# Attention and mixture-of-experts block: chunks of row maxima spread 5 and 7 per head instead of 6

## What was changed

The number of chunks in each slot comes from a table. The first four items of a unit have five chunks (none in slot 3), the last four seven (two in slot 5); a unit has 48 as before, and the first item still begins with chunk 13. All three engines walk the chunks by the same plan.

```diff
@@ -67,16 +67,21 @@
             return m, n - before(c, j)
 
 
+COUNT = [[1, 1, 1, 0, 1, 1]] * HG + [[1, 1, 1, 1, 1, 2]] * HG
+
+
 def plan(s, k):
 
-
-    n = LEAD + SLOTS * s + k
-    nxt, n = n >= PER_UNIT, n % PER_UNIT
-
-    last = n - 2 if n >= 2 else n - 2 + PER_UNIT
-    m, i = chunk_of(last)
-    turned = m if i == WORK[m // HG] - 1 else None
-    return nxt, n, turned, nxt and n >= 2
+    first = LEAD + sum(sum(row) for row in COUNT[:s]) + sum(COUNT[s][:k])
+    found = []
+    for n in range(first, first + COUNT[s][k]):
+        nxt, n = n >= PER_UNIT, n % PER_UNIT
+
+        last = n - 2 if n >= 2 else n - 2 + PER_UNIT
+        m, i = chunk_of(last)
+        turned = m if i == WORK[m // HG] - 1 else None
+        found.append((nxt, n, turned, nxt and n >= 2))
+    return found
 
 
 
@@ -857,12 +862,12 @@
                             at, k0 = divmod(SLOTS * s + k - ago, SLOTS)
                             if at < 0 and u == 0:
                                 continue
-                            _, _, m, nxt = plan(at, k0)
-                            if m is not None and not (nxt and last):
-                                if ago == 2:
-                                    max_row(u + 1 if nxt else u, m)
-                                else:
-                                    max_copy(u + 1 if nxt else u, m)
+                            for _, _, m, nxt in plan(at, k0):
+                                if m is not None and not (nxt and last):
+                                    if ago == 2:
+                                        max_row(u + 1 if nxt else u, m)
+                                    else:
+                                        max_copy(u + 1 if nxt else u, m)
                         if (s, k) == (6, 2) and u < UNITS - 2:
                             high_weights(u + 2)
                         i = {(1, 3): 0, (2, 3): 1, (3, 3): 2, (4, 2): 3}.get((s, k))
@@ -1225,10 +1230,10 @@
                 last = u == UNITS - 1
                 for s in range(ITEMS):
                     for k in range(SLOTS):
-                        nxt, n, _, _ = plan(s, k)
-                        if not (nxt and last):
-                            m, i = chunk_of(n)
-                            row_max(u + 1 if nxt else u, m, i)
+                        for nxt, n, _, _ in plan(s, k):
+                            if not (nxt and last):
+                                m, i = chunk_of(n)
+                                row_max(u + 1 if nxt else u, m, i)
                         q = PRODUCTS.get((s, k))
                         if q is not None and not last:
                             rotate(u + 1, q, WK)
@@ -1519,12 +1524,12 @@
                     for k in range(SLOTS):
                         for kt in SCORES[c][k]:
                             score(u, c, j, kt)
-                        nxt, n, m, turn_nxt = plan(s, k)
-                        if not (nxt and last):
-                            i, kk = chunk_of(n)
-                            max_chunk(u + 1 if nxt else u, i, kk)
-                        if m is not None and not (turn_nxt and last):
-                            turn_max(u + 1 if turn_nxt else u, m)
+                        for nxt, n, m, turn_nxt in plan(s, k):
+                            if not (nxt and last):
+                                i, kk = chunk_of(n)
+                                max_chunk(u + 1 if nxt else u, i, kk)
+                            if m is not None and not (turn_nxt and last):
+                                turn_max(u + 1 if turn_nxt else u, m)
                         q = PRODUCTS.get((s, k))
                         if q is not None and not last:
                             if q == 0:
```

## What the kernel has to compute

```python
x = x + attention(layernorm(x))      # below
x = x + moe(layernorm(x))

q = concat([q_content, rope(q_rope)], -1)            # 8 + 32 features a head
k = concat([k_content, rope(k_rope)], -1)
scores = einsum('bhqd,bhkd->bhqk', q, k) * scale
scores = where(causal, scores, -inf)
out = einsum('bhqk,bhkd->bhqd', softmax(scores), v)  # the softmax subtracts each row's maximum
```

## Baseline

| | before |
|---|---|
| median time | 609.69 us |
| the profiled execution's own time | 613.96 us |
| its span in the profile | 612.2 us |
| PE busy | 518.3 us (85%) |
| VectorE (DVE) busy | 379.9 us (62%) |
| ScalarE (ACT) busy | 305.0 us (50%) |
| granted TensorE clock, mean | 0.906 |

### One profiled run, no edit

One profiled execution on the slowest core, in us unless ns is written; L12 is line 12 of the kernel. 1 busy time (PEld: TensorE's weight loads), 2 busy tenths in 40 slices (PEclk: granted clock), 3 DMA queues, 4 the chain that ended last, 5 costly groups with the idle time before them and its releaser, 6 DMA issues.

```text
span 612.2 us, 10163 instructions
## 1 busy us (share of the span) xinstructions
PE 518.3 (85%) x2770; PEld 317.4 (52%) x2770; DVE 379.9 (62%) x1083; ACT 305.0 (50%) x755; POOL 250.9 (41%) x428
## 2 busy tenths in 40 slices
PE   2998879999998999997986998899868653999991
PEld 1554445446455455453453534435337552999991
DVE  7252688688786887883776589668324540455662
ACT  2623247558467466375356536656624320565650
POOL 6332064363452452542451244754200266344541
PEclk9975599999999999998998899989877895799996
DMA  4069918537358175176065206482320014113113
GB/s 162 18 188 264 298 26 187 141 78 185 90 134 195 24 177 126 30 177 154 2 146 121 53 4 144 105 311 76 78 69 1 19 40 116 55 35 100 34 67 118
DMA packets 43446, 66.52 MB, mean 109 GB/s; under 512 B 14912, under 2 KB 27456, under 8 KB 43168
## 3 DMA queue, kind: packets, MB, share of 16 engines
q1 hardware_dynamic: 40384, 60.59, 38.4%
q0 software_dynamic: 2496, 5.15, 2.5%
q10 hardware_dynamic: 512, 0.13, 0.1%
HBM read 26.10 MB, written 16.99 MB: 70 GB/s over the span
## 4 chain that ended last, share of the span: by engine, by line
PE 62%; DVE 13%; DMA 7%; issue 6%; SPq 4%; ACT 3%; another core or an unknown queue 3%; POOL 1%; ACTq 0%; DVEq 0%; POOLq 0%
PE bank L1405 13%; PE bank L1440 11%; PE bank L1426 9%; PE bank L1645 5%; PE bank L1333 5%; DVE m L1014 4%; DVE bank L1019 3%; DMA stack<-mrow 3%; PE bank L1637 3%; SPq L441 2%; ACT probs L789 2%; PE bank L1337 2%; PE bank L1624 1%; PE bank L1629 1%
## 5 line engine op out<-in xcount | busy, mean ns | idle before, releaser
L789 ACT ACTIVATE probs<-bank 128x512 f32<-128x512 f32 (+3 forms) x384 | 171.7, 492 | 147.2 <-PE bank L1426 144.9
L1405 PE MATMUL bank<-stack 120*128 120x512 f32 (+2 forms) x384 | 153.8, 409 | 18.8 <-DVE m L1019 9.8
L1426 PE MATMUL bank<-stack 121*128 121x512 f32 (+2 forms) x384 | 152.0, 424 | 7.1 <-DMA stack<-mrow 3.2
L678 POOL TENSOR_SCALAR_AFFINE_SELECT probs<-probs 128x128 f32<-128x128 f32 x256 | 72.9, 296 | 148.4 <-ACT probs L789 145.8
L1405 PEld LDWEIGHTS bank<-stack 120*128 120x128 f32 x384 | 75.5, 197 | 103.3 <-issue 40.3
L1014 DVE TENSOR_REDUCE m<-bank 128x1 f32<-128x512 f32 x128 | 88.1, 688 | 21.2 <-PE bank L1405 19.1
L1426 PEld LDWEIGHTS bank<-stack 121*128 121x128 f32 x384 | 71.8, 194 | 53.3 <-ACT probs L789 30.2
L1019 DVE CUSTOM_DVE_ANT_0 bank<-bank,mask 128x128 f32<-128x128 f32 (+3 forms) x128 | 62.5, 506 | 38.7 <-PE bank L1405 35.8
L1440 PE MATMUL bank<-probs,vals 128*9 128x512 f32 (+3 forms) x768 | 82.9, 510 | 0.0
L1019 DVE CUSTOM_DVE_ANT_0 bank<-bank,mask,m 128x128 f32<-128x128 f32 (+3 forms) x128 | 71.1, 555 | 14.9 <-PE bank L1405 6.5
L1259 DVE TENSOR_TENSOR hid<-bank,sg 128x352 f32<-128x352 f32 x46 | 24.1, 524 | 45.8 <-ACT sg L906 39.8
(11 more groups left out here) (173 smaller groups left out, 730.4 us busy)
## 6 DMA issues: line engine op xcount, KB each, us to landing
stack<-rot_kh SPq DMA_DIRECT2D x64, 128.0 KB, 2.4
stack<-rot_qh SPq DMA_DIRECT2D x64, 128.0 KB, 2.4
stack<-content SPq DMA_DIRECT2D x16, 384.0 KB
stack<-rot_kl SPq DMA_DIRECT2D x32, 128.0 KB, 2.4
content<-probs SPq DMA_DIRECT2D x8, 512.0 KB, 5.5
stack<-rot_ql SPq DMA_DIRECT2D x32, 128.0 KB, 2.4
gu_in<-gate_up SPq DMA_DIRECT2D x8, 352.0 KB, 4.0
slot_x<-empty SPq DMA_DIRECT2D x4, 520.0 KB, 4.5
```

The lines of the kernel that those rows point to most:

```text
L678: pool.affine_select(out=tri_p, in_=tri_p, compare_op=ALU.is_ge, fill=0.0, base=0, pattern=[[1, P]], channel_multiplier=-1).then_inc(maske ...
L789: act.activation(probs[c][:, j, p_off(c, kt):p_off(c, kt) + width], ST[(before(c, j) + kt) % len(ST)][:, at:at + width], ACT.Exp, scale=SC ...
L1405: pe.matmul(MX[n % len(MX)][:, 0:width], qs[p][0:QK, j, q0:q0 + P], ks[p][0:QK, j, k0:k0 + width], start=True, stop=True).then_inc(mx_done, 1)
L1426: pe.matmul(ST[n % len(ST)][:, 0:width], ks[p][0:QK + 1, j, P * kt:P * kt + P], qs[p][0:QK + 1, j, q0:q0 + width], start=True, stop=True). ...
```

## Measured

New time over old: 1.0246, so slower.

The changed kernel took 622.77 us (median of 10 runs, 620.70 to 625.74) against 608.59 us for the kernel before, timed beside it: the ratio is 1.0246, 95% interval 1.0216 to 1.0275, so it is slower by about 15 us.

A forecast was written before the change was run, and what follows sets the result against it. TensorE was taken as packed in the attention units, VectorE and ScalarE close behind. 8 x (1.4 - 1.4 + 0.3) + 8 x 1.0, about 10 us, less perhaps 0.4 us a unit, gave +7 us: 616 us, between 605 and 627.

The forecast's parts named there:

- The last row would be turned two slots later: End of each attention unit: the eighth item's row is turned in slot 2 of the seventh item, not 0; TensorE waits.
- That wait would be 1.0 us a unit: Before the eighth item's scores: DMA issued about 276.1, scores due about 277.2, so TensorE waits some 1.0 us per unit.
- The first half of a unit would give back 1.4 us: First four items, TensorE the limit: 4 x 0.35 = 1.4 us shorter; VectorE's relief gives perhaps 0.4 us a unit more.
- The second half would grow by 1.4 us: Last four items: TensorE gains 1.4 us, VectorE 2.6 us; VectorE's limits, above all slot 5's pair, add 0.3 us a unit.
- The other side: First half held by VectorE, row in time: units end about 1 us earlier, 602 us; faster by over 1% given 0.15.

## Afterwards

### Why the prediction was right in direction and wrong in size

The main cause of the loss is the last row of maxima of each unit: its transpose moved two slots later, and its DMA no longer lands before the eighth item's scores. The loss is larger than forecast because in two units the late row also fell behind two fills, transfers of some 500 KB that set the experts' slots to empty. With that row alone copied and sent about 1.1 us sooner by ScalarE, the changed kernel fell from 622.77 to 613.72 us, and its ratio to the kernel before from 1.0246 to 1.0040. By the medians that is 9.1 us; by the ratios, which compare runs on the same chip, 0.0206 x 609 = 12.5 of the 15 us.

- *The last row would be turned two slots later, and TensorE would wait for it in each unit.* Right, in six of eight units. TensorE's waits on rows went from 3.2 us, none of it for a last row, to 12.5 us, of which 11.6 for last rows. The same delay given to the kernel before, with nothing else changed, took it to 620.1 us (ratio 1.0101 to 1.0302).
- *That wait would be 1.0 us a unit, 8 us in all.* Too small, and this is the first term that was mis-sized: the waits alone were 11.6 us, and sending the row sooner gave back 9 to 12.5 us. The forecast took one transfer, 2.1 us from issue to scores without a wait, for all units, and no more than the wait itself. In fact the transfer ran 1.75 to 2.50 us in three units and 4.13 and 4.42 us in two, where two fills of some 500 KB had been issued just ahead. Those two units took 92.15 us together against 82.43 before, and 83.14 with the row sent sooner, so about 9 us of what the profile lost is theirs. The waits were 3.20, 3.38, 0.71, 1.10 and 1.48 us in the first five units and 1.72 us in the last. Behind 3.38 us of waiting TensorE ran 5.3 us (157.7 to 163.0 us) at clock 0.50, its level of 1.2 GHz. That second half took 27.03 us, against 22.48 with the row sent sooner: 4.55 us, 1.2 more than the wait. The Trainium skill, "TensorE: Matmul & The Clock Gate", Part 1, says that throttled is the default state and activity releases it. This stretch agrees, as the clock was back at 1.00 at 163.0 us, after TensorE had been busy for 5.23 of 5.3 us; but with more lead for all chunks the kernel before shows 14 us at 0.50 with TensorE busy 13.88, so activity alone did not release it at once.
- *The first half of a unit would give back 1.4 us for four matmuls and 0.4 us more from VectorE's relief.* Right in direction, too large, and the second mis-sized term. In three units at full clock it was 21.8 us before and 20.65 after, 1.2 us.
- *The second half would grow by 1.4 us of matmuls and 0.3 us for the pair and VectorE.* Somewhat too small. With the row in time it took 22.48, 22.45 and 22.41 us against 19.19, 21.38 and 20.55 us before, 2.1 us more in the mean. The forecast had read this half as 16.7 us, with VectorE busy 13.7: its window ended at 279.00 us, within the eighth item, while that unit runs to 286.38 us. A whole second half takes 20.55 us in an undisturbed unit, with VectorE busy 16.08. So these terms together were forecast at -0.1 us a unit and came to +0.9 us. In the whole kernel, with the row sent sooner, only 0.4% (2.4 us) of loss is left; the lighter first half also helps the unit in which VectorE does the experts' routing, 24.6 us against 28.1.
- *The other side: VectorE holds the first half and the row lands in time, 602 us.* It did not happen: TensorE was busy for all of the shorter first half (20.64 of 20.64 us), and the row was late. But the changed kernel with its chunks running 15 ahead instead of 13, where the row mostly lands in time (1.3 us of waits), takes 604.6 us, ratio 0.9958 (0.9922 to 0.9994). With that lead the balance of five and seven is worth a little; the timing of one row cost more. That two more chunks of lead are no gain by themselves is seen in the kernel before, which they slowed to 616.1 us.

What stays open: why the changed kernel with its chunks 15 ahead is faster than with the row merely sent sooner, by 5 us if each is compared with the kernel before on its own chip (ratios 0.9958 and 1.0040; the medians differ by 9 us). Its second halves are 21.1 to 21.6 us, not 22.4, with all other rows and all chunks two ahead, and which of these does it was not tried. Nor is it shown what share the pair in slot 5 has. With six chunks beside every head and a pair beside the last four, the kernel took 618.6 us, 0.6 to 2.8% over the kernel before, but in its profile most of the difference lies in the first unit, in a stretch at half clock and in a row that met the fills. How much the delay and how much the fills contribute was not separated either, as no run moved the fills.

### What to carry to other kernels

When the same work is spread anew over a pipeline, list for each product the slot in which it is finished and the slot in which it is used, and count the slots between them before summing engine time: here every engine's work was the same, and two slots less on one 2 KB transfer cost more than the balance could bring. Price such a transfer by the worst case of what is queued ahead of it, and a wait of TensorE by what its clock does behind it. If the chain is too short, the cheap mend is to move the small copy and the issue ahead of bulk work on the engine that makes them.

### What the runs showed of the hardware

- A wait of 1.66 us by TensorE was followed by 14 us at clock 0.50 with the engine busy for 13.88 of them, while a wait of 1.77 us in the kernel before, which ended at 197.21 us, left it at 1.00. So the length of the wait alone does not tell what it costs. Nor do the waits before it: in the first unit the kernel before and the one with six chunks and a pair had the same five waits from 77 to 89 us within 0.02 us (0.3 to 0.7 us each), and only the second fell to 0.50, from 88.3 to 98.6 us.
- A 2 KB DMA took 1.75 to 2.50 us from issue to its use in three units and 4.13 and 4.42 us in the two where two fills of some 500 KB had been issued from another queue, the first of them 0.8 to 1.4 us earlier. Other kernels here repeat it: with the first fill 0.21 to 1.34 us ahead of the row it took 3.74 to 3.92 us (four units of three kernels). Where the row was issued first, 0.12 us ahead of the fills, it took 1.75 us.
- Runs of one kernel can scatter by over 2%: 609.8 to 623.7 us in four runs of the kernel 15 ahead with its late row, against 602.8 to 608.9 in ten of the one without. The changed kernel, whose row is late as well, stayed within 620.7 to 625.7 us, so a late row alone does not explain the scatter, and its cause is not shown.
